# Experts' rows fetched by token from rows kept in token order, and the experts' groups one step earlier

## The diff under test

`sorted_x`, its filling and the scatter are gone. The normalised rows are stored in token order to a DRAM buffer `rows` by SyncE (4 plain DMAs per layer). From the positions, VectorE builds one-hot matrices of each token's tile and of its place in it, TensorE sums 16 products of them into a table `token_of` (place x tile), and GpSimd fetches each tile's rows by an indirect DMA with that table, two tiles per group (23 per layer). The groups begin one step earlier, the first weights of the second layer two steps earlier. The biases are folded at step (1, 6) instead of ahead of the periods, and the second layer's weights scaled at (2, 0).

```diff
-GROUP_AT = [at(1, 4), at(1, 6), at(1, 8), ..., at(7, 2), at(7, 4), ..., at(9, 2)]
+GROUP_AT = [at(1, 3), at(1, 5), at(1, 7), ..., at(7, 1), at(7, 3), ..., at(9, 1)]
-FIRST_LOADS = {at(1, 1): 0, at(7, 0): 1}
+FIRST_LOADS = {at(1, 1): 0, at(6, 9): 1}
...
-            def load_rows(self, sp, g):
-                i, n = g % NG, self.tiles(g)
-                lo = 2 * (g % 2)
-                sp.dma_start(xg[:, lo:lo + n, :],
-                             sorted_x[2 * i * P:(2 * i + n) * P, :].rearrange("(n p) d -> p n d", p=P)).then_inc(self.rows_in[g % 2], 16)
+            def load_rows(self, po, g):
+                if g >= 2:
+                    po.wait_ge(self.turned, g - 1)
+                for n in range(self.tiles(g)):
+                    j = 2 * (g % NG) + n
+                    po.indirect_dma_start(out=xg[:, 2 * (g % 2) + n, :], out_offset=None, in_=rows[g // NG],
+                                          in_offset=bass.IndirectOffsetOnAxis(ap=token_of[:, j:j + 1], axis=0)).then_inc(self.rows_in[g % 2], 16)
...
+            def sum_tokens(L):
+                te.wait_ge(r_hot, L + 1)
+                edb.take(te, r_tok, L + 1)
+                for t in range(NTT):
+                    ins = te.matmul(ED[:, 0:NXT], lane_hot[:, t, :], tile_hot[:, t, :], start=(t == 0), stop=(t == NTT - 1))
+                ins.then_inc(r_sum, 1)
...
+                    if s == at(1, 0):
+                        sum_tokens(0)
+                    if s == ROUTE_AT + 3:
+                        sum_tokens(1)
+                    if s == at(1, 6):
+                        fold_biases()
+                    if s == at(1, 7):
+                        out_bias()
...
+            def one_hots():
+                st(nc.vector.tensor_scalar(lane[:, :], posf[:, :], 1.0 / P, None, ALU.mult))
+                st(nc.vector.tensor_tensor(tile_hot, lane[:, :, None].broadcast_to([P, NTT, NXT]),
+                                           tile_no[:, None, :].broadcast_to([P, NTT, NXT]), ALU.is_ge))
+                st(nc.vector.tensor_reduce(tile_of[:, :], tile_hot, AX.X, ALU.add))
+                st(nc.vector.tensor_scalar(tile_of[:, :], tile_of[:, :], -1.0, None, ALU.add))
+                st(nc.vector.tensor_tensor(lane[:, :], lane[:, :], tile_of[:, :], ALU.subtract))
+                st(nc.vector.tensor_tensor(tile_hot, tile_no[:, None, :].broadcast_to([P, NTT, NXT]),
+                                           tile_of[:, :, None].broadcast_to([P, NTT, NXT]), ALU.is_equal))
+                st(nc.vector.tensor_tensor(tile_hot, tile_hot, W["token"][:, :, None].broadcast_to([P, NTT, NXT]), ALU.mult))
+                nc.vector.tensor_tensor(lane_hot, W["lane"][:, None, :].broadcast_to([P, NTT, P]),
+                                        lane[:, :, None].broadcast_to([P, NTT, P]), ALU.is_equal).then_inc(r_hot, 1)
...
-            def scatter(L):
-                po.wait_ge(n_xn, NTT * (L + 1))
-                po.wait_ge(r_pos, L + 1)
-                for t in range(NTT):
-                    po.indirect_dma_start(out=sorted_x, out_offset=bass.IndirectOffsetOnAxis(ap=pos[:, t:t + 1], axis=0),
-                                          in_=xn[:, t * D:(t + 1) * D], in_offset=None).then_inc(r_sorted, 16)
+            def first_rows(L):
+                po.wait_ge(r_tok, L + 1)
+                po.wait_ge(r_kept, 16 * B * (L + 1))
+                for g in (NG * L, NG * L + 1):
+                    ex.load_rows(po, g)
...
+                    if s - 1 in GROUP and GROUP[s - 1] % NG + 2 < NG:
+                        ex.load_rows(po, GROUP[s - 1] + 2)
+                    if s == at(2, 0):
+                        scale_weights()
...
-                    if s == ROUTE_AT + 2:
-                        scatter(1)
+                    if s == ROUTE_AT + 4:
+                        first_rows(1)
...
+            def keep_rows(L, c):
+                sp.wait_ge(n_xn, NTT * L + NT * (c + 1))
+                sp.dma_start(rows[L][c * T:(c + 1) * T, :].rearrange("(n p) d -> p n d", p=P),
+                             xn[:, c * T:(c + 1) * T].rearrange("p (n d) -> p n d", d=D)).then_inc(r_kept, 16)
```

More of the change, by code:

```diff
@@ L33 @@
     "first": (("ident", P), ("L0_wqk", 2 * P), ("sel", 64), ("L0_gw", NE), ("L0_bqk", 2), ("L0_rms", 2)),
-    "second": (("iota8", NTT * NE), ("cnst", 2 * P + NTT + NXT + NE + NE * NE), ("L0_gb", NE), ("L0_wv", 32), ("L0_bv", 32),
+    "second": (("iota8", NTT * NE), ("cnst", 2 * P + NTT + NXT + NE + NE * NE), ("lane", P), ("token", NTT), ("L0_gb", NE), ("L0_wv", 32), ("L0_bv", 32),
                ("L0_wo", D), ("L0_bo", D), ("tab", 36)),
@@ L48, in at @@
     return STEPS * p + k
-GROUP_AT = [at(1, 4), at(1, 6), at(1, 8), at(1, 10), at(2, 1), at(2, 3), at(2, 5), at(2, 7), at(2, 9), at(3, 0), at(3, 2), at(3, 4),
-            at(7, 2), at(7, 4), at(7, 6), at(7, 8), at(7, 10), at(8, 1), at(8, 3), at(8, 5), at(8, 7), at(8, 9), at(9, 0), at(9, 2)]
+GROUP_AT = [at(1, 3), at(1, 5), at(1, 7), at(1, 9), at(2, 0), at(2, 2), at(2, 4), at(2, 6), at(2, 8), at(2, 10), at(3, 1), at(3, 3),
+            at(7, 1), at(7, 3), at(7, 5), at(7, 7), at(7, 9), at(8, 0), at(8, 2), at(8, 4), at(8, 6), at(8, 8), at(8, 10), at(9, 1)]
 GROUP = {s: g for g, s in enumerate(GROUP_AT)}
 LAST_GATHER = {at(9, 9): 5, at(9, 10): 6, at(10, 0): 7, at(10, 1): 8}
-FIRST_LOADS = {at(1, 1): 0, at(7, 0): 1}
+FIRST_LOADS = {at(1, 1): 0, at(6, 9): 1}
 JOIN_AT = [at(4, 2), at(4, 8), at(5, 4), at(6, 2)]
@@ L216, in block_kernel @@
         tiles16 = left[:, 0:P].rearrange("p (e t) -> p e t", t=NTT)
-        before_tile = sb("before_tile", [P, NTT, NE])
+        before_tile = left[:, 0:P].rearrange("p (t e) -> p t e", e=NE)
         totals = left[:, P:2 * P]
@@ L225, in block_kernel @@
         reached = left[:, 2 * P:2 * P + NXT * NE].rearrange("p (j e) -> p j e", e=NE)
-        expertf = sb("expertf", [P, NXT])
+        expertf = left[:, 2 * P + NXT * NE:2 * P + NXT * NE + NXT]
         expert = sb("expert", [P, NXT], mybir.dt.int32)
-        sorted_x = nc.dram_tensor("sorted_x", (NXT * P, D), F32, kind="Internal").ap()
+        lane_hot = moe[:, :].rearrange("p (t k) -> p t k", t=NTT)
+        tile_hot = left[:, 0:NTT * NXT].rearrange("p (t j) -> p t j", j=NXT)
+        lane, tile_of = pickB, best
+        token_of = sb("token_of", [P, NXT], mybir.dt.int32)
+        rows = [nc.dram_tensor(f"rows{L}", (B * T, D), F32, kind="Internal").ap() for L in range(2)]
         sorted_y = nc.dram_tensor("sorted_y", (NXT * P, D), F32, kind="Internal").ap()
@@ L267, in block_kernel @@
         made = sem("constants_made")
-        filled = sem("filled")
         v0_made = sem("v0_made")
@@ L287, in block_kernel @@
         r_exp = sem("r_tile_experts")
-        r_sorted = sem("r_sorted")
+        r_hot = sem("r_one_hots")
+        r_sum = sem("r_tokens_summed")
+        r_tok = sem("r_tile_tokens")
+        r_kept = sem("r_rows_kept")
         back = [sem(f"back{b}") for b in range(B)]
@@ L364, in pe_turn @@
             def pe_turn(self, te, g, turn_bank):
-                te.wait_ge(self.rows_in[g % 2], 16 * (g // 2 + 1))
+                te.wait_ge(self.rows_in[g % 2], 16 * sum(self.tiles(m) for m in range(g % 2, g + 1, 2)))
                 turn_bank.take(te, self.kept, g + 1)
@@ L826, in tensor_program @@
             count_earlier(0)
-            fold_biases()
-            out_bias()
             for p in PERIODS:
@@ L878, in tensor_program @@
                         count_earlier(1)
+                    if s == at(1, 0):
[6 more added lines that the diff above has]
+                        out_bias()
                     if 0 <= b1 < B and k in (2, 4):
                         values1(b1, k // 2 - 1)
+                    if 0 <= b0 < B and k == 8:
+                        inverse_sum(b0)
                     if s in GROUP:
                         ex.pe_up(te, GROUP[s], exb, edb)
-                    if 0 <= b0 < B and k == 8:
-                        inverse_sum(b0)
                     if 0 <= c < B:
@@ L1119, in positions, with keep_tokens @@
                 nc.vector.tensor_copy(pos[:, :], posf[:, :]).then_inc(r_pos, 1)
+            def one_hots():
[10 more added lines that the diff above has]
+                                        lane[:, :, None].broadcast_to([P, NTT, P]), ALU.is_equal).then_inc(r_hot, 1)
+            def keep_tokens(L):
+                dv.wait_ge(r_sum, L + 1)
+                nc.vector.tensor_copy(token_of[:, :], ED[:, 0:NXT]).then_inc(r_tok, 1)
             def tile_experts():
@@ L1228, in fit_q @@
                 if b == 0:
-                    dv.wait_ge(r_sorted, 16 * NTT)
+                    dv.wait_ge(r_kept, 16 * B)
                 nc.vector.tensor_tensor(q2f[:, :], qn[b % 2], M, ALU.mult).then_inc(f.q2, 1)
@@ L1352, in mlp_out @@
                 nc.vector.tensor_tensor(s_out[:, c * T:(c + 1) * T], s_out[:, c * T:(c + 1) * T], M, ALU.add).then_inc(m1.out, 1)
-            dv.wait_ge(made, 3)
+            dv.wait_ge(made, 2)
             norm_stats(0, 0)
```

(40 more changed lines are left out.)

## The computation

```python
xn = _layernorm(x, axis=-1)
s = _L0_attn_ref(xn, ...)
g = _silu(_L0_ffn_ref(xn, ...))      # 8 experts, 128 -> 512 -> 128, one expert per token
x = x + s * g
xn = _layernorm(x, axis=-1)
s = _L1_attn_ref(xn, ...)
g = _silu(_L1_ffn_ref(xn, ...))      # 8 experts, relu, one expert per token
x = x + s * g
```

## Where the time went without the edit

| what | before |
|---|---|
| time, median of 3 executions | 603.87 us (595.96 to 607.71) |
| the profiled execution | 598.53 us, its span 596.8 us |
| mean granted TensorE clock | 0.777 |
| busy: PE, VectorE (DVE), ScalarE (ACT), GpSimd (POOL) | 430.6, 380.7, 209.6, 125.4 us |
| chain of work that ended last | PE 50%, DVE 24%, issue 12%, ACT 8% |
| stretch 370 to 405 us | PE busy 17.41 of 35 us, granted clock 0.50 |
| stretch 405 to 540 us (second layer's experts) | PE busy 119.18 of 135 us, granted clock 0.89 |
| scatter, 32 indirect DMAs on POOL | 31.0 us, 969 ns each |
| gather of outputs, 32 indirect DMAs on POOL | 30.8 us, 962 ns each |

### Profiler output for the unedited kernel

One profiled execution on the slowest core, in us unless ns is written; L12 is line 12 of the kernel. 1 busy time (PEld: TensorE's weight loads), 2 busy tenths in 40 slices (PEclk: granted clock), 3 DMA queues, 4 the chain that ended last, 5 costly groups with the idle time before them and its releaser, 6 DMA issues.

```text
span 596.8 us, 15002 instructions
## 1 busy us (share of the span) xinstructions
PE 430.6 (72%) x6314; PEld 308.8 (52%) x6318; DVE 380.7 (64%) x914; ACT 209.6 (35%) x247; POOL 125.4 (21%) x150
## 2 busy tenths in 40 slices
PE   3762664898787958675768769458998978978736
PEld 1741553765575724433444346226686866865514
DVE  5653593578866697978785868138657743454347
ACT  2302440386735733441142322003621244017222
POOL 6137200010010020121513110721100200001461
PEclk9557597798889776686685866557989988889858
DMA  8764119474745033121440300344444453140112
GB/s 234 240 180 168 32 37 263 128 210 112 198 142 159 10 89 70 28 73 54 111 108 20 96 27 3 104 158 116 133 139 123 137 169 102 34 125 15 29 44 72
DMA packets 48935, 64.04 MB, mean 107 GB/s; under 512 B 9330, under 2 KB 40434, under 8 KB 48610
## 3 DMA queue, kind: packets, MB, share of 16 engines
q1 hardware_dynamic: 40660, 34.10, 21.4%
q0 software_dynamic: 8208, 28.99, 15.6%
HBM read 39.08 MB, written 8.06 MB: 79 GB/s over the span
## 4 chain that ended last, share of the span: by engine, by line
PE 50%; DVE 24%; issue 12%; ACT 8%; another core or an unknown queue 3%; POOL 2%; DMA 1%; SPq 0%; ACTq 0%; DVEq 0%
PE ps_turn L390 9%; PE ps_turn L378 6%; PE ps_proj L777 4%; DVE tsum L1186 3%; PE ps_score L760 3%; DVE gm L1183 3%; PE ps_score L734 3%; PE ps_proj L664 3%; PE ps_proj L806 2%; PE ps_score L795 2%; ACT pT L929 2%; PE ps_proj L673 2%; PE ps_score L754 2%; DVE xn L413 1%
## 5 line engine op out<-in xcount | busy, mean ns | idle before, releaser
L938 ACT ACTIVATE pT<-ps_score 128x1024 f32<-128x1024 f32 x64 | 65.3, 1023 | 145.4 <-PE ps_score L760 63.4
L355 POOL DMA_DIRECT2D wblock<-in_L_we x38 | 20.5, 539 | 211.8 <-issue 211.8
L390 PE MATMUL ps_turn<-wblock,xn 128*128 128x128 f32 x368 | 56.5, 318 | 10.0 <-ACT xn L404 9.2
L929 ACT ACTIVATE pT<-ps_score 128x1024 f32<-128x1024 f32 x32 | 32.6, 1022 | 83.4 <-PE ps_score L608 66.7
L1183 DVE TENSOR_REDUCE gm<-ps_score 128x8 f32<-128x1024 f32 x32 | 39.0, 1219 | 33.6 <-ACT pT L929 21.5
L390 PEld LDWEIGHTS ps_turn<-wblock,xn 128*128 128x128 f32 x368 | 53.8, 232 | 12.3 <-ACT xn L404 11.3
L378 PE MATMUL ps_turn<-xgT,wblock 128*128 128x128 f32 x368 | 51.5, 297 | 8.6 <-issue 7.2
L378 PEld LDWEIGHTS ps_turn<-xgT,wblock 128*128 128x128 f32 x368 | 48.0, 209 | 11.1 <-issue 9.0
L1287 DVE TENSOR_REDUCE gm<-ps_score 128x16 f32<-128x1024 f32 x32 | 38.9, 1216 | 17.0 <-PE ps_score L734 15.8
L777 PE MATMUL ps_proj<-pT,v 128*18 128x64 f32 x1024 | 31.1, 245 | 18.4 <-issue 17.2
L1481 POOL DMA_INDIRECT moe<-sorted_y,pos x32 | 30.8, 962 | 55.0 <-DMA sorted_y<-ys 28.6
(11 more groups left out here) (270 smaller groups left out, 870.9 us busy)
## 6 DMA issues: line engine op xcount, KB each, us to landing
wblock<-in_L_we POOLq DMA_DIRECT2D x38, 578.0 KB, 5.3
wblock<-in_L_we SPq DMA_DIRECT2D x8, 578.0 KB
qT<-xs SPq DMA_DIRECT2D x24, 128.0 KB, 2.5
q2raw<-xn SPq DMA_DIRECT2D x24, 128.0 KB
xg<-sorted_x SPq DMA_DIRECT2D x22, 128.0 KB, 2.7
sorted_y<-ys SPq DMA_DIRECT2D x22, 128.0 KB, 1.8
eq<-xs SPq DMA_DIRECT2D x18, 128.0 KB, 2.5
ek<-xl SPq DMA_DIRECT2D x18, 128.0 KB
```

The source lines that it names most:

```text
L390: ins = te.matmul(EX[:, n * P:(n + 1) * P], hT[:, n, c * P:(c + 1) * P], w2[:, 2 * (g % 2) + n, c * D:(c + 1) * D], start=(c == 0), stop=( ...
L929: nc.scalar.activation(th[:, n % 2, :], SLOT[PLACE["p1", 0, b, n]], ACT.Tanh, scale=0.5).then_inc(f.th, 1)
L938: nc.scalar.activation(pT[:, n % 2, :], SLOT[PLACE["p2", L, b, u]], ACT.Exp).then_inc(s.p, 1)
```

## A guess before measuring

Where the change acts, no engine's own work was taken to bound the kernel. Terms of -31, +6, +6 to +16, +8 and 0 us summed to between -11 and -1 us; leaning to the better end, 593 us, between 577 and 609.

## Measured

Change in run time: +3.7%.

The changed kernel took 621.96 us in the median of 10 executions (618.22 to 629.14), the kernel before 600.52 us beside it (595.96 to 607.71). The ratio is 1.0372, with a 95% interval of 1.0328 to 1.0417: slower, where a small gain had been forecast, from 603.87 us (the median of three executions) to 593. Executions of one kernel differ by some 2%; medians are of all of them, and ratios leave out those more than 1.5% above the fastest, so that a difference of ratios (one point is 6 us) and one of medians are not quite the same.

The account below looks back on a forecast made before the run.

Parts of the forecast that it names:

- The scatters stall the other engines and their removal is worth 31 us: Routing of both layers: scatter bursts on GpSimd lose about 17 us on TensorE, 14 us on ScalarE and VectorE; removal -31 us.
- 46 fetches cost 12 to 22 us: Indirect fetches, 23 per layer: +6 us for the opening bursts of four, +6 to +16 us for the other 38.
- The first four of each layer: Four indirect fetches in a row open each layer's groups, priced like a gather burst that held TensorE 2.63 us: 2 x 3 us.
- each pair is over before such a stall has grown: Other 38 fetches, in some 20 pairs among the groups: each ends before a long stall grows, 0.3 to 0.8 us a pair.
- The table costs 8 us for two layers, half hidden: Between routing and first group: one-hots some 4.5 us, 16 small matmuls up to 5 us, half hidden; +8 us for two layers.
- The earlier groups remove no work, so 0: Groups started earlier fill the gap between routing and first group but remove no work: 0 us.
- The strongest way to the other side: Each pair of fetches holds the engines its whole 2.5 us, 20 pairs cost 50 us, about 635 us; slower by over 2%: 0.11.

## Review

### Why the prediction was wrong

**The main cause.** The changed kernel is slower because the way it finds its rows, and the earlier steps of its groups, cost more than the scatter that it drops. Three costs lie end to end on the path that sets the end: 46 indirect fetches on GpSimd, 17.7 us (with plain loads in their place the kernel took 604.25 us for 621.96); the float32 products that make the table, 17.4 us (with bf16 operands 604.56 us); and the groups' new steps, 12.0 us (with the old steps 610.00 us). With all three taken back it took 576.58 us, at a ratio of 0.956 to the kernel before, 26 us below it (19 to 34). By ratios to the kernel before, 26 us were won and 49 lost, which makes the 22 us (621.96 us for 600.52) that were measured.

**The scatters stall the other engines and their removal is worth 31 us: right, as far as shown.** TensorE's context matmuls that took 20 us in the second layer's routing now take 2.25 us. In the first, of ScalarE's two waits the later went from 6.44 to 1.50 us; the earlier, 7.90 us, became one of 11.10 us for TensorE, which makes the table there, and with the table's products in bf16 one of 4.53 us. With the other costs taken back, 26 us were left, net of the one-hots on VectorE. These run from 377.42 to 382.62 us in the second layer, 5.2 us, where 4.5 us had been worked out. The 26 us also hold the later folding of the biases, which no run set apart from the scatter.

**46 fetches cost 12 to 22 us: right in sum, wrong in detail.** Measured were 17.7 us, and 22 us when the kernel before was given indirect loads alone. The first four of each layer were put at 3 us, read from a 2.63 us wait of TensorE beside a gather. That wait is there in the changed kernel too, where that gather is issued 9 us earlier, with VectorE as its releaser; it was not the gather's. Between the two profiles, with fetches and with plain loads, four in a row cost 1.6 and 2.1 us. And "each pair is over before such a stall has grown" is false: a pair by itself stretched 32 small matmuls from 0.45 to 1.81 us, one shortly behind another pair from 0.44 to 2.96 us, and the granted clock behind that was 0.53 instead of 1.00, so that four more matmuls took 3.65 us instead of 1.95. Yet 17.7 us less 3.7 for the first four of both layers leave 0.7 us for each of some 20 pairs, inside the 0.3 to 0.8 us that had been taken; that other waits cover the rest of a stall is likely, but no run shows it.

**The table costs 8 us for two layers, half hidden: the step that failed by most.** Per layer 4.5 us of one-hots and up to 5 us of products had been added up, and half of it was taken as hidden (half of twice 9.5 us is 9.5, not 8). Nothing hid them: TensorE walks its program in order, stood 3.58 us in the first layer and 7.22 us in the second until VectorE's one-hots were there, and then worked 7.02 us on the products in each, 24.8 us in all. In the second layer the operand of its next 32 context matmuls had been ready since 375.81 us, but they stood behind the products and ran at 389.63 us; whether they could have gone first wasn't tried. VectorE waited 6.66 us for the sum and GpSimd for VectorE. The products were mis-sized too, if less: they were priced at half of a row of 0.69 us that shows a float32 matmul as "x2". One product is recorded twice there: the program has 184 matmuls at the w1 line and the trace counts 368, and the 16 products stand as 32. By the whole row they would come to 11 us; measured were 7.02 us at the lower clock (granted 0.50 from 382.7 to 389.7 us). With the same 16 products in bf16 they took 0.60 us and the kernel 17.4 us less; the wait for the one-hots stayed, 7.23 us in the second layer even with all three costs taken back. The Trainium skill, "FP8 and Floating Point Precision", section "TensorE Precision Notes", says that a true float32 product takes four passes through the array. The trace has more than a factor of four between the two, 7.02 us to 0.60, with the weight loads in it.

**The earlier groups remove no work, so 0: the second step that failed.** Put back at their old steps alone, the groups saved 12.0 us. One step earlier, a group's weights fell due at a step where GpSimd first waits for VectorE's MLP statistics; the load left at 495.56 us, TensorE stood 5.49 us and then took 3.75 us, at a granted clock of 0.50, over matmuls that take about 2 at the upper clock. With nothing but the order of these two turned round on GpSimd, the kernel took 612.22 us, 9.7 us less (some 7 us by the ratios to the kernel before, 1.0250 for 1.0372), and the wait was gone. Across that place alone TensorE gained 6.1 us. The rest of the 12.0 us stays open; 6.8 us of the gain with the old steps lay in the first layer, where no MLP runs.

**The strongest way to the other side** was named as pairs of fetches that hold the engines for their whole 2.5 us, 50 us in all and 635 us. The side was right and the size was not: the pairs made up 17.7 us of it, and two costs that had been put at 8 and 0 us the rest.

Two more things stay open. The bf16 products saved 12.8 us directly, and the median fell by 17.4; single executions of that kernel differ by 10 us. And the folding of the biases now stands among the steps, where TensorE waits 5.19 us for VectorE at 92.63 us; taking that back alone wasn't tried.

### What to carry to other kernels

An indirect DMA on GpSimd can be paid for by the engines that run beside it, here in a stall of instructions and, for TensorE, in the clock afterwards; count the indirect DMAs that replace it, not the bytes. Work put between routing and the first group counts in full where an engine that walks its program in order has to wait for it, so a table is made there with the cheapest operands that hold its numbers, and before it is called hidden, what stands behind it in each program is read. Before a group of work is moved by a step, read for each engine's program what stands ahead of its DMA issues in the new step.

### What the runs showed of the hardware that had not been expected

- Two indirect DMAs of 128 rows in a row, issued within 2.3 us, already held up TensorE: 32 matmuls of 64x64 in 1.81 us for 0.45, or in 2.96 us for 0.44 when another pair had gone 1.5 us before. In the kernel before, 64 such matmuls ran at full pace in a stretch of 0.80 us with a DMA share of 1.00. With plain loads on SyncE's queue in their place the kernel took 17.7 us less. The Trainium skill, "DMA: Bandwidth & Descriptors", section "SWDGE vs HWDGE vs iDMA", sends plain transfers to SyncE or ScalarE and irregular ones to GpSimd, which matches the two kinds of load tried here. No run here shows what in a fetch holds up the other engines; the traces name only "issue" and "remote".
- A float32 product of 128x128 by 128x23 cost 0.44 us in a row of 16 (7.02 us), at a granted clock of 0.50; in bf16, at the same place and clock, 0.04 us (0.60 us).
- Savings of 17.7, 17.4 and 12.0 us from three edits sum to 47.1 us, and all three together saved 45.4 us (by the ratios 52 and 49, the latter with 7 us to either side): in this program, whose engines walk one list of steps, costs at different steps added up.
